# Row maxima by key-tile pairs, b + relu(a-b), reduced on VectorE; q and k projections interleaved

### What does this kernel compute?

```python
# mixture layer ("ffn" of layer 0), twice
q = jnp.einsum('btc,hdc->bhtd', x, Wq)
k = jnp.einsum('btc,hdc->bhtd', x, Wk)
scores = jnp.einsum('bhid,bhjd->bhij', q * scale, k)
probs = jax.nn.softmax(scores, axis=-1)
attn = jnp.einsum('bhij,bhjd->bihd', probs, v)      # v mixed from experts by top-2 gates
# causal layer, once
a = jnp.einsum('nhtd,nhsd->nhts', q, k) / math.sqrt(q.shape[3])
a = jnp.where(causal_forbidden[None, None], -jnp.inf, a)
a = jax.nn.softmax(a, axis=3)
y = jnp.einsum('nhts,nhsd->nthd', a, v)
# the order of the sublayers
x = x + 0.5 * ffn0(ln(x)); x = x + attn0(ln(x)); x = x + 0.5 * ffn0(ln(x))
x = x + 0.5 * ffn1(ln(x)); x = x + attn1(ln(x)); x = x + 0.5 * ffn1(ln(x))
```

### Which lines change?

For each query tile the key tiles are taken in neighbouring pairs (a, b). VectorE forms the difference of the float16 keys of each pair once per head (`k_d`). One matmul of four pairs gives the difference of the scores a-b in bank 0 ("diff"), a second one the scores of the b tiles in bank 1 ("top"). ScalarE writes relu(a-b) to SBUF as float32, and one VectorE instruction adds it to b from PSUM and reduces to the maximum. A block of 512 columns thus stands for 1024 keys in two pieces; ScalarE evacuates one of the two and VectorE reads the other. The copies, the folds and the joins of partial maxima fall away. The headroom, before subtracted from the maximum, becomes the bias of the exponential. Pieces are dealt to steps by a cost; projections stand between maxima; what VectorE does with a step's maxima moves into the next step, ahead of that step's low part, and the halves of outputs (`output_hi`, `output_lo`) move one and two steps later.

```diff
+            def both(i, h):
+                return [("diff", i, h), ("top", i, h)]
...
+                pieces += [("k", 0, 0), ("k", 1, 0), ("q", 0, 0)] + both(0, 0) + both(1, 0) + [("k", 2, 0)] + both(2, 0) + both(3, 0) + [("k", 3, 0)]
+                for i in range(QB):
+                    pieces += both(i, 1)
+                for c in range(1, NCH):
+                    pieces += [("q", c, 0), ("row", c - 1, 0)]
+                    for i in range(QB * c, QB * (c + 1)):
+                        pieces += both(i, 0) + both(i, 1)
...
+                bank_of.append({"diff": 0, "top": 1}.get(kind, 1 - bank_of[-1] if bank_of else 0))
...
-            SPREAD = ST - 5
-            at_step = [[p for p in range(NP - 1) if p * SPREAD // NP == i] for i in range(ST)]
-            at_step[SPREAD + 2].append(NP - 1)
+            cost = [{"q": 4, "k": 4, "v": 2, "row": 2, "diff": 0, "top": 4}[q[0]] for q in pieces]
+            FULL, SPREAD = sum(cost), ST - 2
+            at_step = [[] for i in range(ST)]
+            for p in range(NP):
+                at_step[sum(cost[:p + (pieces[p][0] == "diff")]) * SPREAD // FULL].append(p)
...
# TensorE, a piece
+                            if kind == "diff":
+                                keys = k_d[:, 4 * h * P:4 * h * P + w]
+                            else:
+                                keys = k_a[:, slot, :].rearrange("p (m two c) -> p m two c", two=2, c=P)[:, 4 * h:last_m, 1, :]
...
# ScalarE
-                            act.activation(fold[:, gr % 2, i % 2, kc * QC:kc * QC + w], bank[:, 0:w], ACT.Copy,
-                                           scale=1.0 / MAX_UNIT).then_inc(sem["work_copied"], 1)
+                            act.activation(relu_d[:, pair_of[i, h] % 2, 0:w], bank[:, 0:w], ACT.Relu).then_inc(sem["work_copied"], 1)
...
-                                           scale=SCORE_SCALE).then_inc(sem["exp_done"], 1)
+                                           bias=headroom[:, :], scale=SCORE_SCALE).then_inc(sem["exp_done"], 1)
...
# VectorE, behind the low half of a k projection
+                                dve.tensor_tensor(k_d[:, i * QC // 2:(i + 1) * QC // 2].rearrange("p (m c) -> p m c", c=P), tiles[:, :, 0, :],
+                                                  tiles[:, :, 1, :], ALU.subtract).then_inc(sem["k_diff"], 1)
...
+                            dve.tensor_tensor_reduce(out=sums[:, 0:w], in0=bank[:, 0:w], in1=relu_d[:, pair_of[i, h] % 2, 0:w], scale=1.0 / MAX_UNIT,
+                                                     scalar=-3.0e38, op0=ALU.add, op1=ALU.max, accum_out=mx_part[:, i, h:h + 1]).then_inc(free, 1)
...
-                            for k, half in enumerate(folds[gr][1:]):
-                                if k:
-                                    dve.wait_ge(sem["folded"], past["folded"] + n * NF + fold_before[gr] + k)
-                                dve.tensor_tensor(buf[:, :, 0:half], buf[:, :, 0:half], buf[:, :, half:2 * half], ALU.max).then_inc(sem["folded"], 1)
...
# VectorE, the step loop
-                                for p in at_step[i]:
-                                    if pieces[p][0] in "qkv":
+                                if i:
+                                    for p in at_step[i - 1][uses_first(i - 1):]:
                                         use(n + 1, 1 - slot, p)
+                                for p in at_step[i][:uses_first(i)]:
+                                    use(n + 1, 1 - slot, p)
                             if i + AHEAD - 1 < ST:
                                 low_parts(n, i + AHEAD - 1)
...
                             if not last:
-                                for p in at_step[i]:
-                                    if pieces[p][0] not in "qkv":
+                                if i == ST - 1:
+                                    for p in at_step[i][uses_first(i):]:
                                         use(n + 1, 1 - slot, p)
```

### Where does the old version spend its time?

The page is one execution under the profiler, slowest core; times in us unless marked ns, Lnnn a source line. Parts: engine busy times, 40 slices in busy tenths (PEclk is TensorE's granted clock), DMA queues, the critical chain, the costliest instruction groups (busy, mean ns, idle before and its releaser), DMA issues. The chain is left out here.

```text
span 4889.1 us, 98619 instructions
## 1 busy us (share of the span) xinstructions
PE 4091.9 (84%) x34827; PEld 2612.4 (53%) x34827; DVE 3655.4 (75%) x5130; ACT 3426.4 (70%) x5614; POOL 69.3 (1%) x47
## 2 busy tenths in 40 slices
PE   4489888898898978888889984698988988889877
PEld 2245555555555655555555562455555555555655
DVE  6678887887887857777777747687887887888555
ACT  4378878887887747777777744577887887887322
POOL 0000000000000000000000000000000000000011
PEclk8689999999999989999999987799999999999988
DMA  3612111111111110000000005311111111111200
GB/s 91 147 34 24 19 17 21 17 17 18 22 16 17 20 25 1 2 1 2 2 2 2 1 35 128 79 18 22 18 17 17 23 17 17 21 18 17 57 1 9
DMA packets 460418, 125.90 MB, mean 26 GB/s; under 512 B 414064, under 2 KB 450032, under 8 KB 459904
## 3 DMA queue, kind: packets, MB, share of 16 engines
q1 hardware_dynamic: 459904, 118.95, 14.1%
HBM read 64.39 MB, written 54.53 MB: 24 GB/s over the span
## 5 line engine op out<-in xcount | busy, mean ns | idle before, releaser
L1043 DVE TENSOR_TENSOR prob<-prob 128x1024 f16<-128x1024 f32 (+2 forms) x1472 | 1740.4, 1216 | 314.7 <-ACT prob L895 284.1
L879 ACT ACTIVATE fold<-psum 128x512 f16<-128x512 f32 (+1 forms) x2688 | 1491.5, 593 | 71.2 <-PE psum L754 23.3
L797 PE MATMUL psum<-vpack,prob 128*128 128x129 f16 x10368 | 1440.9, 222 | 48.1 <-DVE prob L1043 25.0
L799 PE MATMUL psum<-vpack,prob 128*128 128x129 f16 x10368 | 1435.4, 221 | 0.0
L895 ACT ACTIVATE prob<-psum 128x1024 f32<-128x1024 f32 x1216 | 1234.7, 1021 | 45.4 <-PE psum L774 42.9
L750 PE MATMUL psum<-qkv 128*128 128x512 f16 (+1 forms) x2688 | 1020.6, 381 | 227.2 <-ACT fold L879 171.1
L797 PEld LDWEIGHTS psum<-vpack,prob 128*128 128x128 bf16 x10368 | 1015.9, 98 | 308.6 <-ACT o_sb L907 74.6
L799 PEld LDWEIGHTS psum<-vpack,prob 128*128 128x128 f16 x10368 | 1021.2, 98 | 263.3 <-issue 48.1
L773 PE MATMUL psum<-qkv 128*128 128x512 f16 (+3 forms) x2688 | 1016.1, 378 | 66.4 <-ACT prob L895 47.9
L774 PE MATMUL psum<-qkv 65*128 65x512 f16 (+3 forms) x2688 | 1017.5, 379 | 0.0
L1011 DVE TENSOR_TENSOR fold<-fold 128x2048 f16<-128x2048 f16 (+3 forms) x1040 | 765.8, 736 | 97.0 <-ACT fold L879 71.4
(11 more groups left out here) (188 smaller groups left out, 2690.8 us busy)
## 6 DMA issues: line engine op xcount, KB each, us to landing
pv_dram<-arena SPq DMA_DIRECT2D x32, 512.0 KB, 4.0
v_dram<-arena SPq DMA_DIRECT2D x16, 1024.0 KB, 6.5
vpack<-v_dram SPq DMA_DIRECT2D x32, 512.0 KB, 7.1
o_dram<-o_now SPq DMA_DIRECT2D x128, 128.0 KB, 1.9
arena<-o_dram SPq DMA_DIRECT2D x128, 128.0 KB
mix_dram<-shared SPq DMA_DIRECT2D x8, 256.0 KB, 2.3
shared<-mix_dram SPq DMA_DIRECT2D x128, 16.0 KB, 2.8
qkv<-in_L_ffn_TW SPq DMA_DIRECT2D x8, 256.0 KB, 3.8
```

The source lines that it names most:

```text
L797: pe.matmul(o_ps[:, b, 0:2 * D + 1], p_hi(i)[:, cols], v, start=kt == 0 and b % 2 == 0, stop=False, skip_group_check=True)
L799: mm = pe.matmul(o_ps[:, b, 0:2 * D + 1], p_lo(i)[:, cols], v, start=False, stop=end, skip_group_check=True)
L879: act.activation(fold[:, gr % 2, i % 2, kc * QC:kc * QC + w], bank[:, 0:w], ACT.Copy, scale=1.0 / MAX_UNIT).then_inc(sem["work_copied"], 1)
L1043: ins = dve.tensor_tensor(p_lo(i)[:, lo:up], prob[:, i % PB, lo:up], p_hi(i)[:, lo:up], ALU.subtract)
```

### How fast was the old version?

| | |
|---|---|
| time, median of 3 runs | 4912.83 us (4895.82 to 4923.28) |
| the profiled execution | 4890.86 us, span 4889.1 us |
| busy over the span: PE, VectorE, ScalarE | 4091.9, 3655.4, 3426.4 us |
| a causal stretch of 200 us, 2400 to 2600: PE, VectorE, ScalarE busy, granted clock | 178.15, 151.26, 151.63 us, 0.99 |
| the last head of the first mixture layer and its end, 1600 to 1800: the same | 169.54, 137.91, 113.00 us, 0.94 |

### What happened to the run time?

Change in run time: +6.2%.

| | before | after |
|---|---|---|
| time, median | 4904.32 us | 5206.11 us |
| ratio, with its 95% interval | | 1.0623 (1.0567 to 1.0678) |
| span of the profiled execution | 4889.1 us | 5204.2 us |
| start of the first mixture layer to that of the causal layer | 1750.4 us | 1825.8 us |
| start of the causal layer to that of the second mixture layer | 1104.4 us | 1263.7 us |

The change is slower by 302 us. The three stages account for 314 of the 315 us between the spans: 75 and 80 us in the mixture layers and 159 us in the causal one. Their starts are the small memsets of GpSimd that open each layer.

The account below looks back on a forecast made before the run. PE, with VectorE close behind, was to set the pace once ScalarE stopped holding PE up. Mixture heads 150 us off, causal 15 off, first heads 15 back: net 150 off, predicted 4765 us, range 4650 to 4910.

Parts of the forecast that it names:

- Work removed: Mixture layers, per head: 32 of 64 PSUM evacuations, 19 us, off ScalarE; VectorE's 24.2 us of folding replaced by similar work.
- The head of 90 us with 81 us of TensorE: Mixture layers: a head takes 90 us with PE busy 81, so it can fall towards 81 us, not below.
- Price of the fused reduction: VectorE: 32 add-and-maximum reductions of 512 columns a head at 0.70 to 0.75 us, 22 to 24 us.
- The fear that it would take 1.2 us: Fused reduction from PSUM at half rate: VectorE 16 us more a head, kernel about 5060 us; slower given 0.12.
- ScalarE stops holding PE up: Mixture layers: PE, VectorE close behind, sets the pace; about half the fall from 90 towards 81 us, 5 us a head.
- the two engines waiting for each other: Steps with two top halves: PE and VectorE wait over one PSUM bank, 0.3 to 0.5 us about ten times a head.
- the 75 forecast for each: The two mixture layers: 5 us off in each of 30 heads, 150 us together.
- The causal layer: PE already busy 178 of 200 us, ScalarE and VectorE idle a quarter: 1 us off in each of 15 heads, 15 us.
- PE's columns stay the same: TensorE's matmul columns: unchanged by the change, 81 us busy a head.
- the first heads cost 15 us more: First head of each layer: nothing else hides the chain of the two banks, giving some 15 us back.

### Why was the prediction wrong?

**The cause.** The kernel takes 5206 us instead of 4904 mostly because TensorE stands still at the one PSUM bank of the b blocks (the scores of the second tile of each pair) until VectorE has read the block before, and the matmuls behind wait with it, in one step for 1.98 us. In the window 500 to 1500 us it waited 97.9 us for the fused reduction; the copies of before had cost it 49.7 us. With ScalarE copying the block out and freeing the bank, at the price of 32 more copies a head in the mixture layers, the kernel took 4923.9 us, 282 of the 302 us less. With VectorE still freeing it, but one pair to a step instead of none, one or two in the mixture layers, it took 4991.3 us and each mixture stage was over 20 us faster than before the change.

**Work removed, right in the mixture layers, not everywhere.** The forecast took 19 us a head off ScalarE, left VectorE about where it was and TensorE's columns too. ScalarE's score blocks fell from 1491.5 to 800.5 us, and its busy time by 527 us over the kernel: the bias of the exponential, for which the sum had no term, gave over 100 us back. VectorE's fell by 54. TensorE's work held in the mixture layers, with as many matmuls as before; in the causal layer it grew, as said below. The head of 90 us with 81 us of TensorE came from 200 us of the trace; over 1000 us it is 94.7 with 84.2, about the same room between the two.

**Price of the fused reduction, nearly right.** It was put at 0.70 to 0.75 us from a subtraction of 512 columns. It took 689 ns, and 85 ns for a second instruction that reads the accumulator, 0.77 us. The fear that it would take 1.2 us, which gave 5060 us, was not what happened: the slowdown came with a cheap reduction. The Trainium skill, in VectorE: DVE Perf Modes, section The TRN2 errata, gives 691 ns for a float32 tensor_tensor add of 512 columns. The fused form measured here comes to the same, 689 ns. The Trainium skill, in VectorE: DVE Perf Modes, section Two Vector instructions with no wait between them, says that an operation which also writes out its accumulator is two instructions. The trace agrees, with the row of 85 ns.

**The failed step: "ScalarE stops holding PE up", so that a head gets halfway down to TensorE's 81 us.** The wait for ScalarE's copies was taken to go with ScalarE's load, and only 3 to 5 us a head were set down for a new one. The wait was for a bank, and the b block's bank got a new owner. Where a step holds two pairs, VectorE frees it only after a low part (its split of a step's probabilities, 1.37 us), once a head after an output block too. The forecast did name the two engines waiting for each other, at 0.3 to 0.5 us ten times a head, 3 to 5 us. The number of waits was right, the size was not: the trace has about eleven a head of 0.87 us in the mean, 9.7 us a head, and the longest are 2.0 us, because the second b block waits for the low part and the reduction, and not for the reduction alone. The gain that it was set against was too large as well: dealt evenly, with the wait down to 29.8 us per 1000, the mixture stages gain 30 and 23 us, and with ScalarE freeing the bank 27 and 21 us, not the 75 forecast for each.

**The causal layer, wrong in sign.** It was to gain 15 us because TensorE was busy 178 of 200 us; it lost 159 us, half of the whole. Spare time on ScalarE and VectorE was taken for safety, but it says nothing of how long a chain through both is. With ScalarE freeing the bank the stage takes 1185.7 us instead of 1263.7, so 78 us are that bank. Of the other 81 us no run shows the cause, but the trace of that kernel tells where they lie: TensorE is busy 43 us more than before the change (1020.3 against 976.8 us) and idle 38 us more. The forecast's "PE's columns stay the same" missed this. The score columns are the same, but they come in 48 pieces a head instead of 40, some only 128 columns wide, and the causal mask takes 512 matmuls of 128 columns in place of 256 of 128 or 256, so 8592 matmuls instead of 8208. How much of the 43 us is this and how much the lower granted clock (0.95 against 0.97) was not separated. Of the idle time, 19 us are longer waits for the maxima that TensorE transposes into the row (23.2 against 3.9 us). With VectorE freeing the bank, even dealing takes off 6 us and leaving the bias out 2 us, both too little to tell from noise; projections first costs 25 us there, and 120 us with ScalarE's copy, where TensorE waits 132.4 us for those maxima.

**The rest.** Moving the projections in front of all pairs took off 34 us, leaving the bias out 37 us. That the first heads cost 15 us more was not separated.

### What carries over to other kernels?

When an engine's work is moved, list who frees each buffer afterwards and what stands in front of the freeing instruction in that engine's queue: the producer pays for all of it, here with 97.9 us of 1000, though neither engine was full. A change that unloads one engine can be repaired by giving back part of the load, if that engine frees the buffer sooner. And deal handshakes evenly, one to a step: in the mixture layers that alone was worth 215 us, with the same instructions, while in the causal layer fewer steps with two brought only 6 us. And look at what an order hides: with the projections moved in front, TensorE's wait for the maxima in the causal layer rose from 12.9 to 78.4 us.

### What did the runs show of the hardware?

A bias read from a column in SBUF makes the exponential of 1024 columns take 1108 ns instead of 1019 to 1021. The Trainium skill, in ScalarE: Activation LUTs, section What ACT_TABLE_LOAD costs, states that each such pointer operand adds about 93 ns. The trace comes near, with 87 to 89. Leaving the bias out took 127 us of work off ScalarE, and 37 us off the kernel, on an engine that was busy 56% of the time.

The fused reduction of 512 columns took 689 ns with one operand in PSUM and 690 ns with both in SBUF, so there was nothing to pay for reading PSUM.
